# Two small state products moved to an earlier place in TensorE's order of work, in a decoder layer on one core

### Which function is being tuned?

```python
x = _layernorm(x + attn(x))            # hk, hv carried from token to token; p = softmax(q hk); o = p hv
x = _layernorm(x + xattn(x, ctx_1024)) # sim = (q k^T) * decay; ret = sim v; group norm; * silu gate
x = _layernorm(x + ffn(x))             # gelu(x w1 + b1) w2 + b2
```

### What does the change do?

In TensorE's order for one step, `a_state` moves from behind the gate projection to between the two halves of the attention logits, ahead of the transposes of x1 (`b_x1T`). `b_state` moves from the same place to between the transposes of kx and the query projection (`b_q`). The step is used seven times. The waits inside the two functions, the banks, the shapes and the order of the other engines stay.

```diff
                 if a is not None:
                     a_kbT(a)
                     a_logits(a, 0)
+                    a_state(a)
                 if b is not None:
                     b_x1T(b)
                 if a is not None:
                     a_logits(a, 1)
                 if b is not None:
                     b_kxT(b)
+                    b_state(b)
                     b_q(b)
                 if c is not None:
                     b_rgT(c)
                 if b is not None:
                     b_gate(b)
-                if a is not None:
-                    a_state(a)
-                if b is not None:
-                    b_state(b)
                 if a is not None:
                     a_paT(a)
```

### What does the profiler show before the change?

One profiled execution on the slowest core, in us unless ns is written; L12 is line 12 of the kernel. 1 busy time (PEld: TensorE's weight loads), 2 busy tenths in 40 slices (PEclk: granted clock), 3 DMA queues, 4 the chain that ended last, 5 costly groups with the idle time before them and its releaser, 6 DMA issues.

```text
span 387.9 us, 8913 instructions
## 1 busy us (share of the span) xinstructions
PE 373.0 (96%) x3382; PEld 334.6 (86%) x3382; DVE 292.8 (75%) x562; ACT 220.7 (57%) x399; POOL 168.3 (43%) x145
## 2 busy tenths in 40 slices
PE   8999998999999999999999999999899999999994
PEld 6889896888998899899889889988788889989893
DVE  4586898789789968968987887898767467483645
ACT  4998579546356454555644556484456365373540
POOL 2023123394565459247555734836251174240303
PEclk9999999999999999999999999999999999999999
DMA  6757010110001001000000102200000001001011
GB/s 227 220 164 273 28 56 2 29 54 2 3 27 54 0 27 54 0 26 18 37 0 27 54 0 86 79 2 2 0 3 2 0 2 54 3 11 45 1 56 54
DMA packets 9320, 17.25 MB, mean 44 GB/s; under 512 B 1360, under 2 KB 3792, under 8 KB 8912
## 3 DMA queue, kind: packets, MB, share of 16 engines
q1 hardware_dynamic: 9296, 16.92, 13.1%
HBM read 14.82 MB, written 2.10 MB: 44 GB/s over the span
## 4 chain that ended last, share of the span: by engine, by line
PE 55%; POOL 12%; issue 11%; DVE 11%; ACT 9%; POOLq 0%; DVEq 0%; ACTq 0%
PE bank L486 12%; PE bank L639 11%; PE bank L646 10%; PE bank L426 5%; POOL rr L1631 4%; PE bank L571 4%; POOL rn L1606 3%; PE bank L344 3%; DVE work_c L1335 2%; PE bank L588 2%; POOL x1b L1621 2%; ACT x L909 1%; DVE work_a L1283 1%; POOL rsA L1610 1%; PE bank L477 1%
## 5 line engine op out<-in xcount | busy, mean ns | idle before, releaser
L1145 ACT ACTIVATE hid<-bank,B 128x512 f32<-128x512 f32 x32 | 22.0, 688 | 29.9 <-PE bank L639 29.7
L1335 DVE TENSOR_TENSOR work_c<-bank,Mask 128x512 f32<-128x512 f32 x48 | 30.3, 684 | 9.8 <-PE bank L571 9.7
L646 PE MATMUL bank<-W2h,hidh 128*128 128x256 f32 x128 | 36.4, 284 | 0.1
L646 PE MATMUL bank<-W2l,hidh 128*128 128x256 f32 x128 | 35.9, 280 | 0.0
L646 PE MATMUL bank<-W2h,hidl 128*128 128x256 f32 x128 | 35.8, 280 | 0.0
L1187 DVE TENSOR_TENSOR hidl<-hid,hidh 128x512 fp32r<-128x512 f32 x32 | 22.5, 719 | 16.8 <-ACT hidh L1147 16.8
L1601 POOL TENSOR_TENSOR cTl<-cT,cTh 128x512 fp32r<-128x512 f32 x8 | 10.3, 1284 | 42.4 <-ACT cTh L829 42.4
L639 PE MATMUL bank<-x2Th,W1h 128*128 128x512 f32 x64 | 25.8, 404 | 0.0
L646 PEld LDWEIGHTS bank<-W2h,hidh 128*128 128x128 f32 x128 | 24.1, 188 | 1.8 <-issue 0.9
L909 ACT ACTIVATE x<-x1b,nmB,rsB 128x256 f32<-128x256 f32 x16 | 8.7, 593 | 29.4 <-POOL nmB L1613 29.4
L639 PE MATMUL bank<-x2Tl,W1h 128*128 128x512 f32 x64 | 25.1, 393 | 0.0
(11 more groups left out here) (243 smaller groups left out, 1351.0 us busy)
## 6 DMA issues: line engine op xcount, KB each, us to landing
work_c<-in_x_feat SPq DMA_DIRECT2D x8, 256.0 KB, 3.2
cT<-in_c_feat SPq DMA_DIRECT2D x8, 256.0 KB, 2.9
xres<-in_x_tok SPq DMA_DIRECT2D x8, 256.0 KB, 2.6
W<-in_w SPq DMA_DIRECT2D x2, 1024.0 KB, 6.3
xTp<-in_x_feat SPq DMA_DIRECT2D x7, 256.0 KB, 2.6
out_rows<-xo SPq DMA_DIRECT2D x3, 512.0 KB, 2.7
work_b<-in_rope SPq DMA_DIRECT2D x1, 1024.0 KB, 5.6
out_rows<-xo SPq DMA_DIRECT2D x4, 128.0 KB, 1.9
```

The lines of the kernel that those rows point to most:

```text
L646: last = mm(down_out(n, t), h[:, f % HR, t * P:(t + 1) * P], w, start=f == 0 and m == 0 and (t % 2 == 0 or not whole), stop=f == NF - 1 an ...
L1145: activation(hid[:, f % HR, :], bank[up_bank(n, f)][:], ACT.Gelu, bias=B1[:, f:f + 1]).then_inc(s_h, 1)
L1335: v.tensor_tensor(quarters(Sb[n % RS], 4), quarters(bank[banks[n % len(banks)]][:], 4), causal_four, ALU.mult).then_inc(s_Sb, 1)
```

### How long did it take before?

| | |
|---|---|
| time, median of 3 runs | 389.0 us (388.95 to 389.14) |
| the profiled execution | 389.75 us, its span 387.9 us |
| granted clock of TensorE | 0.998 |
| TensorE busy (PE) | 373.0 us, 96% |
| VectorE (DVE) | 292.8 us, 75% |
| ScalarE (ACT) | 220.7 us, 57% |
| GpSimd (POOL) | 168.3 us, 43% |
| the chain that ended last, by engine | PE 55%, POOL 12%, issue 11%, DVE 11%, ACT 9% |
| GpSimd's two powers of rr (lines 1628 and 1631) | 2953 and 2904 ns each, 8 times each |

### What happened to the run time?

Change in run time: +0.15%.

With both state products moved the kernel takes 389.69 us (median of 22 runs, 389.01 to 390.45), and 389.03 us before (22 runs, 388.47 to 389.63). The ratio is 1.0015, interval 1.0008 to 1.0021: slower by 0.31 to 0.82 us.

A forecast was written before the change was run, and what follows sets the result against it. The prediction took the chain through GpSimd's root and VectorE up to qx to set the pace, not TensorE alone, though 96% busy. Gaining 0.04 us over seven steps, 389.0 - 0.3 = 388.7 us, between 387.4 and 389.9.

The forecast's parts named there:

- the sum: Whole kernel: 0.04 us gained per step over seven steps, 0.3 us in all, 389.0 - 0.3 = 388.7 us.
- No work is added or removed: TensorE: two state products, about 0.45 us each as they pipeline, only move away from behind the gate.
- the products fill the gaps: TensorE, loop step: attention state covers 0.31 us ahead of the norm's transposes, cross state 0.19 us before the query projection.
- the query projection is pushed by 0.40 us: TensorE, loop step: 0.90 - 0.31 - 0.19 = 0.40 us, projection's end from 186.63 to 187.03 us.
- the 0.19 us shown as idle: TensorE, loop step: the query projection's wait, claimed to cover 0.19 us of the cross state.
- VectorE does not notice: VectorE, loop step: busy with the softmax until about 187.4 us, so the projection ending at 187.03 us delays nothing.
- 0.04 us per step is gained: Between qx and its transposes: at most 0.1 us per step to gain, 0.04 us expected, though the gate ends 0.50 us earlier.
- The rival that was named: Cross state waits for ScalarE's copy: projection 0.9 us later, rotation some 0.3 us late in seven steps, 391 us; slower 0.20.
- The other rival: TensorE sets the pace after all: 0.50 us gained in each of seven steps, 385.5 us; faster 0.28.

### Why was the prediction wrong?

The forecast was 388.7 us, a gain of 0.3 us; the kernel became slower by 0.66 us in the medians (0.31 to 0.82). That 389.69 us still lies between 387.4 and 389.9 us is luck: no term of the sum stood for a loss in the first step.

The main cause: in the first of the seven steps, the one ahead of the loop, the query projection on TensorE left only 0.17 us of slack to the rotation of the query, VectorE's next work on it, and the cross attention's state product now stands in front of the projection. The projection starts 0.56 us later there, VectorE stands idle for 0.25 us until it is through, the scores come 0.39 us later, and nothing later gives that back: at the last output rows it is 0.38 us. With the old order put back in this one step, and the new one kept in the six others, the kernel took the time of before (ratio 0.9999, 0.9988 to 1.0011). With both products moved in this one step alone, and the cross state computed twice there, the scores of the step came 0.86 us later than before and the kernel was slower by 0.21% (0.10 to 0.31%).

Point by point:

1. *No work is added or removed, and the gain can only come from gaps of TensorE.* Right: the busy times agree within 2 us of TensorE's 373 us and within 0.6 us on the others.
2. *In a loop step the products fill the gaps and the query projection is pushed by 0.40 us.* Right in kind, too large: it starts 4.83 us after the transposes of the keys before and 5.04 us after, 0.21 us later. The cross state found more room than the 0.19 us shown as idle, which is counted from the shown end of the transposes of kx. These pass on after 0.45 us (184.21 to 184.66 us after) and the projection came 0.79 us after their start (184.14 to 184.93 us before), which leaves 0.34 us.
3. *VectorE does not notice, because it is busy with the softmax until after the projection has ended; 0.04 us per step is gained ahead of the transposes of qx.* The first half is right for the loop. The last pass of the projection now starts at 186.47 us and takes 0.28 us, to 186.75 us; the rotation starts at 187.29 us without a wait. The time that TensorE saves turns into a gap of 0.65 us ahead of the next transposes, which wait for VectorE. The gain did not come: from the end of qx to its transposes it is 0.10 us before (189.84 to 189.94) and 0.11 us after (189.77 to 189.88), and the five loop steps together take 165.94 us before and 165.98 us after.
4. *The sum was made over seven equal steps.* This is the step that failed. What decides is how far the projection is pushed, and its slack: the time from the end of its last pass to the start of the rotation. The lines before the change, of a loop step and then of the first step:

```profile
180.10 0.60 PE L426 MATMUL bank<-Ident,work_a 128*128 128x128 f32 x4
184.14 0.61 PE L426 MATMUL bank<-Ident,work_c 128*128 128x128 f32 x4
184.20 0.68 DVE L1187 TENSOR_TENSOR x1Tl<-bank,x1Th 128x512 fp32r<-128x512 f32 x1
186.35 0.28 PE L486 MATMUL bank<-RQGh,x1Tl 128*128 128x256 f32 x1
187.37 0.68 DVE L1309 TENSOR_TENSOR work_c<-bank,work_b 128x512 f32<-128x512 f32 x1
...
51.70 0.69 DVE L1187 TENSOR_TENSOR x1Tl<-bank,x1Th 128x512 fp32r<-128x512 f32 x1 [0.26 <-ACT x1Th L829]
53.92 0.28 PE L486 MATMUL bank<-RQGh,x1Tl 128*128 128x256 f32 x1
```

And the same after, the transposes of the keys and the last pass in the loop step, and the last pass in the first step:

```profile
180.03 0.60 PE L426 MATMUL bank<-Ident,work_a 128*128 128x128 f32 x4
186.47 0.28 PE L486 MATMUL bank<-RQGh,x1Tl 128*128 128x256 f32 x1
...
53.98 0.28 PE L486 MATMUL bank<-RQGh,x1Tl 128*128 128x256 f32 x1
```

In the loop the slack was 0.74 us (187.37 - 186.63) and the push is 0.21 us. In the first step the distance was 0.21 us (54.41 - 54.20), of which 0.04 us pass even when VectorE stands waiting (54.26 to 54.30 us after), and the push is 0.56 us: 0.56 - 0.17 = 0.39 us, the loss. The first step differs twice. No sequence is in its last phase (c is absent), so VectorE has no rnm to compute, the normalised output of the cross attention, and no wait for GpSimd's root ahead of x1Tl, the lower part of x1 that the projection needs. x1Tl starts 3.58 us after the transposes of the keys there and 4.10 us in the loop; so TensorE goes from the transposes of kx to the projection in 0.36 us there, with no room for the cross state, and in 0.79 us in the loop. And the softmax's subtraction ahead of the rotation takes 0.69 us there and 1.22 us in the loop, 0.53 us, which is the difference between the two slacks. This split is read from the trace; no run took one of the two away.

5. *The rival that was named: the projection pushed by the full 0.9 us, the rotation 0.3 us late in every one of seven steps, 391 us.* The mechanism is the one that happened, a rotation 0.4 us late behind a pushed projection, but in one step, not in seven, and by plain order on TensorE: the cross state did not have to wait for ScalarE's copy of the values. The 0.3 us was too large by its own terms: a projection ending at 186.63 + 0.9 = 187.53 us against a VectorE free at about 187.4 us makes it 0.1 to 0.2 us.
6. *The other rival: TensorE sets the pace, 385.5 us.* Not in the loop. In the last step TensorE had no idle time ahead of the transposes of pa before, and the step gained: from the scores of the step before, 32.79 us instead of 32.98 us. It was given back at once, at the next transposes that wait for ScalarE's x: they begin 207.58 us after the scores of the first step before and 207.60 us after (at 267.14 and 267.06 us).

What stays open is a part of the size. The traces, one of each kernel, give 0.38 us, the medians 0.66 us; the interval from 0.31 to 0.82 us holds both. The start alone differs by up to 1.05 us between six profiled executions (transposes of the keys in the first step at 47.07 to 48.12 us), more than the whole effect. Whether the rest is more than that scatter was not tried.

The Trainium skill, page "Perfetto Trace Analysis", section "Optimization Strategy", says that kernels can have several regimes, in which the most contended engine differs, and that gaps are to be looked for within the regime of interest. The second part fits this case: the loop hides a push of 0.21 us per step entirely, the step ahead of it passes on 0.39 us of 0.56 us. That the most contended engine differs between the two is not shown here.

### What carries over to other kernels?

In a software pipeline the steps ahead of and behind the loop lack phases, and with them the waits that leave gaps for filler work and slack for what it pushes; read both from the rows of each kind of step before a term is multiplied by the number of steps. Filler work for an idle engine belongs behind, not in front of, the instruction that another engine is waiting for, unless the gap is as long as the filler in every step. When two executions differ more at their start than by the effect, measure stages from a common event in the traces.

### What did the runs show of the hardware that was not expected?

The softmax's subtraction on VectorE, with two operands in SBUF, takes 0.69 us in the first step, where GpSimd is idle, and 1.20 to 1.22 us in the five loop steps. In the loop GpSimd works beside it, by its timeline before:

```profile
180.65 2.90 POOL L1631 TENSOR_TENSOR rr<-rr,Half 128x16 f32<-128x16 f32 x1
...
185.60 1.29 POOL L1643 TENSOR_TENSOR f_all<-f_all,e_all  x1
186.85 1.75 POOL L1601 TENSOR_TENSOR xTpl<-xTp,xTph 128x512 fp32r<-128x512 f32 x1
```

GpSimd's subtraction ends at 186.89 us, VectorE's, which began at 186.22 us, at 187.44 us, 0.55 us after it. GpSimd's next subtraction, which begins meanwhile, takes 1.75 us; in the first step, where it began ahead of VectorE's sum of the rotated keys, it took 1.28 us and the sum 1.68 us:

```profile
49.62 1.28 POOL L1601 TENSOR_TENSOR xTpl<-xTp,xTph 128x512 fp32r<-128x512 f32 x1
49.76 1.68 DVE L1316 TENSOR_TENSOR work_c<-work_c 128x512 f32<-128x512 f32 x1
```

VectorE's rotation, which has an operand in PSUM, takes 0.68 us beside GpSimd's work from 186.85 us on. The Trainium skill, page "SBUF — State Buffer", section "Who interferes with whom", says that a VectorE instruction with two inputs in SBUF contends with a GpSimd instruction that reads SBUF, and that the order of issue decides which of them is blocked; these rows agree. One row does not fit a block that lasts as long as GpSimd's instruction: during GpSimd's power of 2.90 us from 180.65 us the loop's sum of the rotated keys, two operands in SBUF, took 0.69 us:

```profile
181.84 0.69 DVE L1316 TENSOR_TENSOR work_c<-work_c 128x512 f32<-128x512 f32 x1
```

By these rows 0.53 us of the 0.74 us of slack that made this change harmless in the loop come from an instruction that takes longer beside GpSimd's work. No run took GpSimd's work away there.
